# A one-core decoder layer: load order, width of a context operand, engines of four small steps, and all instruction orders changed

## The edit

- Loads: `cT` is built four times over on the host, so that one transfer writes all 128 partitions; 4 of its 16 tiles are loaded, then `w13` (one semaphore for each half, the gate weights split among them), then the other 12 tiles, then `vB`. Half of the selector is cleared on chip, no longer loaded.
- The context parts: the scaling of `cT` and its masked copy go from POOL to ACT (the mask is folded into a column of scales, `low_inv`); the subtraction stays on POOL.
- The gate: the scores from tanh go from DVE to ACT, the square of the gate from DVE to POOL. Its factor 4 goes away, and constants elsewhere (0.25 and 2.0) make up for it.
- The lists of DVE, ACT, POOL and PE are in a new order, with other turns for the work done once.

```diff
             sp.dma_start(x_all[:, HEAD_TILES:], x[:, HEAD_TILES:]).then_inc(ld_x[1], 16)
-            sp.dma_start(select[:], sel).then_inc(ld_sel, 16)
-            for slot in range(4):
-                sp.dma_start(cT[slot * 32:(slot + 1) * 32].rearrange("p t n -> p (t n)"), ctx_t).then_inc(ld_ctxt, 16)
-            sp.dma_start(vB[:].rearrange("p t b q h d -> p (t b q h d)"), ctx_v).then_inc(ld_ctxv, 16)
+            sp.dma_start(select[0:4 * XP], sel).then_inc(ld_sel, 16)
+
+            def load_context(part, tiles):
+                sp.dma_start(cT[:, tiles], ctx_t[:, tiles]).then_inc(ld_ctxt[part], 16)
+
+            load_context(0, slice(0, CTX_TILES))
             for kc in range(KC):
...
-            sp.dma_start(w13[:, :, (2 * NE + 2) * P:], gate).then_inc(ld_ffn13, 16)
+                sp.dma_start(w13[:, kc, (2 * NE + 2) * P:], gate[:, kc]).then_inc(ld_ffn13[kc], 16)
+            load_context(1, slice(CTX_TILES, ntiles))
+            sp.dma_start(vB[:].rearrange("p t b q h d -> p (t b q h d)"), ctx_v).then_inc(ld_ctxv, 16)
...
             V.memset(ones[:], 1.0).then_inc(set_up, 1)
+            V.memset(select[4 * XP:], 0)
...
+                if part == 1:
+                    V.tensor_scalar(low_inv[:], peak_inv[:, ntiles:], cst[:, C_LOW:C_LOW + 1], None, ALU.mult).then_inc(c_low, 1)
...
-            def gate_scores(t):
-                dve.wait_ge(gate_th, at(t, gate_th, 1))
-                V.tensor_scalar(scores, tanh_g[:], 0.25, 0.25, ALU.mult, ALU.add).then_inc(route, 1)
...
-            def gate_powers(t):
-
-                dve.wait_ge(s_ready, at(t, s_ready, 1))
-                V.scalar_tensor_tensor(out=gate_s[:, 1], in0=gate_s[:, 0], scalar=4.0, in1=gate_s[:, 0],
-                                       op0=ALU.mult, op1=ALU.mult).then_inc(sh_ready, 1)
...
             def high_part_w13(n):
                 kc, cols = chunk13[n]
-                act.wait_ge(ld_ffn13, LOADS13)
+                act.wait_ge(ld_ffn13[kc], LOADS13)
                 S.copy(w13h[:, kc, cols], w13[:, kc, cols]).then_inc(w13_hi, 1)
...
+            def scale_context(t):
+
+                if t == 0:
+                    act.wait_ge(c_low, 1)
+                if t in (0, CTX_TILES):
+                    act.wait_ge(ld_ctxt[t // CTX_TILES], 16)
+                if t > 0:
+                    act.wait_ge(c_ready, at(t, c_ready, 0))
+                S.activation(cn[:], cT[:, t], ACT.Copy, scale=peak_inv[:, ntiles + t:ntiles + t + 1]).then_inc(c_half, 1)
+
+            def context_high(t):
+                S.activation(c_hi[:], cT[:, t], ACT.Copy, scale=low_inv[:, t:t + 1]).then_inc(c_half, 1)
...
+            def gate_scores(t):
+                act.wait_ge(gate_th, at(t, gate_th, 1))
+                S.activation(scores, tanh_g[:], ACT.Copy, scale=0.25, bias=0.25).then_inc(gate_sc, 1)
...
             def context_parts(t):
 
-                if t == 0:
-                    pool.wait_ge(ld_cst, 16)
-                    pool.wait_ge(ld_ctxt, 64)
-                    pool.wait_ge(peak_chain, 2)
+                pool.wait_ge(c_half, at(t, c_half, 2))
                 if t > 0:
                     pool.wait_ge(cs_ready, at(t, cs_ready, 0))
-                inv = peak_inv[:, ntiles + t:ntiles + t + 1]
-                G.tensor_scalar(cn[:], cT[:, t], inv, None, ALU.mult).then_inc(c_scaled, 1)
-                pool.wait_ge(c_scaled, at(t, c_scaled, 1))
-                G.tensor_tensor(c_hi[:], cn[:], cst[:, C_LOW:C_LOW + 1].broadcast_to([P, HID]), ALU.mult).then_inc(c_half, 1)
-                pool.wait_ge(c_half, at(t, c_half, 1))
                 G.tensor_tensor(c_part[:], cn[:], c_hi[:], ALU.subtract).then_inc(c_ready, 1)
+
+            def square_scores(t):
+                pool.wait_ge(s_ready, at(t, s_ready, 1))
+                if t > 0:
+                    pool.wait_ge(h_ready, at(t, h_ready, 0))
+                G.tensor_tensor(gate_s[:, 1], gate_s[:, 0], gate_s[:, 0], ALU.mult).then_inc(sh_ready, 1)
...
-            run(dve, turn, 4, 5)
+            run(dve, turn, 2, 6)
...
-            run(act, turn, 4, 5)
+            run(act, turn, 2, 7)
...
-            run(pool, turn, 3, 6)
+            run(pool, turn, 2, 7)
...
-            run(pe, turn, 4, 6)
+            run(pe, turn, 3, 6)
```

More of the change, by code:

```diff
@@ L34 @@
 WCHUNK = 4
+CTX_TILES = 4
 HEAD_TILES = 2
@@ L172, in decoder_layer @@
         cn = sb("cn", [P, HID])
+        low_inv = sb("low_inv", [P, ntiles])
         c_hi = sb("c_hi", [P, HID], F16)
@@ L214, in decoder_layer @@
         ACC = bank("ACC")
-        ld_att, ld_ffn13, ld_ffn2, ld_cst = [sem(f"ld_att{k}") for k in range(4)], sem("ld_ffn13"), sem("ld_ffn2"), sem("ld_cst")
+        ld_att, ld_ffn13, ld_ffn2, ld_cst = [sem(f"ld_att{k}") for k in range(4)], [sem(f"ld_ffn13_{k}") for k in range(KC)], sem("ld_ffn2"), sem("ld_cst")
         ld_x, ld_ctx, ld_ctxv = [sem("ld_x0"), sem("ld_x1")], sem("ld_ctx"), sem("ld_ctxv")
@@ L679, in residual_c, with turn @@
                     dve.wait_ge(y_ready, at(t, y_ready, 0))
-                V.scalar_tensor_tensor(out=resC[:], in0=ACC[:, 0:HID], scalar=0.5, in1=x2[:, t % 2],
+                V.scalar_tensor_tensor(out=resC[:], in0=ACC[:, 0:HID], scalar=2.0, in1=x2[:, t % 2],
                                        op0=ALU.mult, op1=ALU.add).then_inc(resC_ready, 1)
-            def turn(i, t0, t1, t2, t3, t4):
-                if i == 5:
+            def turn(i, t0, t1, t2, t3, t4, t5):
+                if i == 3:
+                    peaks_tiles(1)
+                if t4 is not None:
+                    h_low(t4, 0)
+                if t2 is not None:
+                    mean_variance(t2, stA, bnA, varA_ready)
+                if t4 is not None:
+                    times_up(t4, 1)
+                if i == 2:
+                    ternary(1)
+                if t5 is not None:
+                    residual_c(t5)
+                if i == 5:
+                    low_part_w13(2)
+                if i == 3:
+                    peaks_tiles(2)
+                    peaks_rest_scales()
+                if t1 is not None:
+                    mask_k(t1)
+                if t5 is not None:
+                    sums(t5, stC, resC, resC_ready, bnC)
+                if t4 is not None:
+                    gated(t4, 2)
+                if t3 is not None:
+                    denominators_b(t3)
+                if i == 4:
+                    low_part_w13(0)
+                if i == 3:
                     peak_maxima(1)
-                if i == 6:
-                    low_part_w13(1)
                 if t3 is not None:
@@ L691, in turn @@
                     h_low(t4, 1)
+                if i == 1:
+                    weight_scales(0)
+                    ternary(0)
+                if t4 is not None:
                     times_up(t4, 2)
@@ L694, in turn @@
                     maxima_a(t1, 0)
[L695 to L705, removed]
+                if i == 4:
+                    v_scales(1)
                 if t1 is not None:
@@ L709, in turn @@
                     low_maxima_a(t1)
+                if t3 is not None:
+                    sums(t3, stB, resB, resB_ready, bnB)
+                if i == 2:
+                    weight_scales(1)
+                    peak_maxima(0)
+                if i == 3:
+                    score_scale()
+                if i == 2:
+                    ternary(2)
+                if t3 is not None:
+                    mean_variance(t3, stB, bnB, varB_ready)
+                if i == 4:
+                    low_part_w13(1)
@@ new lines, in turn @@
+                if i == 3:
+                    head_exponent_scales()
+                if t4 is not None:
+                    gated(t4, 3)
+                if i == 3:
+                    peak_scales_rest()
+                if i == 1:
+                    peaks_head()
+                if t4 is not None:
+                    times_up(t4, 3)
+                if i == 5:
+                    low_part_w13(3)
+                if t4 is not None:
+                    h_low(t4, 2)
+                if t2 is not None:
+                    maxima_b(t2, 0)
@@ L710, in turn @@
                 if t4 is not None:
                     gated(t4, 4)
-                    h_low(t4, 3)
-                if i == 4:
-                    peak_scales_head()
+                if t2 is not None:
+                    maxima_b(t2, 1)
+                if i == 2:
+                    v_scales(0)
                 if t4 is not None:
                     times_up(t4, 4)
-                if i == 5:
-                    head_exponent_scales()
+                if t3 is not None:
+                    x_low(t3)
@@ L719, in turn @@
+                if t5 is not None:
+                    mean_variance(t5, stC, bnC, varC_ready)
                 if t2 is not None:
[L720 to L726, removed]
+                    maxima_b(t2, 2)
                 if i == 3:
-                    ternary(2)
-                if t2 is not None:
-                    maxima_b(t2, 1)
```

(223 more changed lines are left out.)

100 lines of the change are left out of this document (24 added, 76 removed).

## The program it belongs to

```python
x = _layernorm(x + _L0_attn_ref(x, w_q, w_k, w_v, w_o))      # bitlinear q, k, v, o; rope; softmax
x = _layernorm(x + _L0_xattn_ref(x, ctx_512, ctx_512))       # softmax(q k / sqrt(8)) v
...
def _L0_ffn_ref(x, gate_w, w1, w2, w3, ws1, ws2, ws3):
    scores = sigmoid(xf @ gate_w.T)
    top_scores, sel_idx = top_k(scores, 2)
    for k in range(2):
        xs = xf * top_scores[:, k][:, None]
        h = silu(einsum('td,ehd->teh', xs, w1)) * einsum('td,ehd->teh', xs, w3)
        routed = routed + einsum('teh,te,edh->td', h, one_hot(sel_idx[:, k]), w2)
    shared = silu(xf @ ws1.T) * (xf @ ws3.T) @ ws2.T
    return shared + routed
x = _layernorm(x + _L0_ffn_ref(x, ...))
```

## The kernel as it stood

| | |
|---|---|
| time, median of 3 runs | 414.79 us (414.4 to 414.96) |
| profiled execution | 415.32 us, its span 413.4 us |
| PE busy | 362.7 us (88%) |
| DVE busy | 339.4 us (82%) |
| ACT busy | 274.5 us (66%) |
| POOL busy | 186.8 us (45%) |
| chain that ended last, by engine | PE 56%, DVE 18%, issue 7%, ACT 2%, POOL 2% |
| DMA | 14.35 MB; engines about 90% busy in the first four of 40 slices |

### Profiler output for the unedited kernel

How to read it: one execution, slowest core, us unless ns; L and a number is a source line. 1 busy time by engine, 2 the same in 40 slices (tenths; PEclk the granted TensorE clock), 3 DMA queues, 4 the chain that set the end, 5 groups by cost and what they waited for, 6 DMA issues and landing times.

```text
span 413.4 us, 13713 instructions
## 1 busy us (share of the span) xinstructions
PE 362.7 (88%) x5243; PEld 307.4 (74%) x5258; DVE 339.4 (82%) x1031; ACT 274.5 (66%) x654; POOL 186.8 (45%) x363
## 2 busy tenths in 40 slices
PE   0371667999999999999999999999999999999993
PEld 0260456788888888888888888888888888887872
DVE  5973775698989898989989898989798989977672
ACT  2333774777778687778677777777777868574541
POOL 1431735774545464554636363635354536331211
PEclk9999996899999999999999999999999999999997
DMA  8997000000000000000000000000000000000000
GB/s 289 287 273 254 0 2 2 3 2 2 15 3 15 2 4 15 2 15 3 16 2 15 2 16 2 15 2 15 4 14 2 12 6 2 14 4 14 15 4 23
DMA packets 7249, 14.35 MB, mean 35 GB/s; under 512 B 912, under 2 KB 5776, under 8 KB 6672
## 3 DMA queue, kind: packets, MB, share of 16 engines
q1 hardware_dynamic: 7184, 13.47, 10.5%
HBM read 11.37 MB, written 2.10 MB: 33 GB/s over the span
## 4 chain that ended last, share of the span: by engine, by line
PE 56%; DVE 18%; issue 7%; ACT 2%; POOL 2%; DVEq 0%; POOLq 0%; ACTq 0%
PE UP L1444 15%; PE ACC L1465 13%; PE PB L1383 4%; PE PA L1342 3%; PE TR L1452 3%; DVE cs L566 3%; PE PB L1400 2%; PE PB L1402 2%; DVE gate_s L640 2%; PE PB L1370 2%; DVE ug L648 2%; PE PA L1331 2%; PE PA L1329 2%; DVE resA L556 2%; DVE attB L594 1%
## 5 line engine op out<-in xcount | busy, mean ns | idle before, releaser
L1010 ACT ACTIVATE th<-UP,gate_s 128x128 f32<-128x128 f32 x128 | 39.6, 361 | 30.7 <-PE UP L1444 30.5
L572 DVE TENSOR_REDUCE mB<-PB 128x8 f32<-128x512 f32 x64 | 42.3, 683 | 12.6 <-PE PB L1383 12.5
L1444 PE MATMUL UP<-w13h,xTh 128*128 128x512 f32 (+1 forms) x160 | 51.9, 405 | 0.2 <-DVE xTl L600 0.2
L969 ACT ACTIVATE probsB<-PB,b_scale 128x512 f32<-128x512 f32 x64 | 44.3, 693 | 9.3 <-PE PB L1402 9.1
L1171 POOL TENSOR_TENSOR rope<-rope_c,rope_s 128x256 f32<-128x256 f32 x16 | 12.8, 797 | 78.5 <-DVE rope_s L493 78.5
L1465 PE MATMUL ACC<-w2h,hTh 128*128 128x256 f32 x144 | 45.9, 319 | 1.1 <-DVE hTl L673 1.1
L1444 PE MATMUL UP<-w13h,xTl 128*128 128x512 f32 (+1 forms) x160 | 46.6, 372 | 0.0
L1444 PE MATMUL UP<-w13l,xTh 128*128 128x512 f32 (+1 forms) x160 | 46.4, 371 | 0.0
L1465 PE MATMUL ACC<-w2l,hTh 128*128 128x256 f32 x144 | 40.3, 280 | 0.0
L1465 PE MATMUL ACC<-w2h,hTl 128*128 128x256 f32 x144 | 40.2, 279 | 0.0
L665 DVE SCALAR_TENSOR_TENSOR hh<-UP,gate_s,ug 128x128 f32<-128x128 f32 x128 | 38.7, 344 | 0.6
(11 more groups left out here) (162 smaller groups left out, 1069.1 us busy)
## 6 DMA issues: line engine op xcount, KB each, us to landing
cT<-ctx_t SPq DMA_DIRECT2D x4, 512.0 KB, 16.8
w<-w SPq DMA_DIRECT2D x4, 512.0 KB, 15.6
out<-y SPq DMA_DIRECT2D x16, 128.0 KB, 1.7
x_all<-x SPq DMA_DIRECT2D x1, 1792.0 KB, 9.5
vB<-ctx_v SPq DMA_DIRECT2D x1, 1152.0 KB, 22.2
w2f<-w SPq DMA_DIRECT2D x1, 1024.0 KB, 5.7
select<-sel SPq DMA_DIRECT2D x1, 768.0 KB, 12.3
c_all<-ctx SPq DMA_DIRECT2D x1, 512.0 KB, 5.6
```

The costliest lines, as they stand in the source:

```text
L572: V.tensor_reduce(mB[:, k * 8:k * 8 + 8], heads(PB[k % 2][:], SEQ), axis=AX.X, op=ALU.max).then_inc(mB_done, 1)
L969: S.activation(probsB[:, 4 * k:4 * k + 4].rearrange("p h t -> p (h t)"), PB[k % 2][:], ACT.Exp, scale=b_scale[:, t:t + 1]).then_inc(probsB ...
L1010: last = S.activation(th[:, k, e * P:(e + 1) * P], UP[k][:, e * P:(e + 1) * P], ACT.Tanh, scale=gate_s[:, 0, ex:ex + 1] if n else 0.5)
L1444: last = T.matmul(UP[m % 2][:, 0:w_], a[:, t % 2, k], (w13h, w13l)[w][:, k, first:first + w_], start=(n == 0), stop=(n == 5))
```

## Forecast, written ahead of the run

The prediction took a load to set the pace while the pipeline fills and PE to bound the middle of the run. It summed 414.8 - 6 (start) - 3.5 (middle) to about 405 us, between 397 and 412.

## Measured

Faster: a run takes 3.1% less time than it did.

The changed kernel takes 401.85 us (400.76 to 402.63), the kernel before 414.6 us in the same comparison: ratio 0.9689, 95% interval 0.9662 to 0.9715. It is 12.75 us faster; the forecast was 9.8 us. The profiled spans fell from 413.4 to 399.0 us; the profiled execution of the changed kernel is the fastest of its four (400.76 us), so that the spans lie further apart than the medians.

What follows compares the result with a forecast made beforehand.

Steps and rivals of the forecast that it cites:

- The start: While the pipeline fills: up weights land some 10 us sooner, removing about 6 of 7.4 us before the first tile's rounding.
- The middle: In about 14 full turns, where PE bounds: moved steps and new orders give 0.2 to 0.3 us a turn, 3 to 4 us.
- The 1.05 us a tile taken off DVE: Gate steps in the full turns: moving them takes 0.17 and 0.88 us a tile off DVE.
- The end: The end of the run: should stay as it is.
- The other side: Full turns: new orders make PE wait 0.7 us more in each of 14, losing 10 us, near 419 us; slower 0.11.

## Afterwards

### Why the prediction came out nearly right, with its middle mis-sized

The forecast was 405 us, and 401.85 us was measured. Most of the gain comes from the new orders of the instructions: put on top of the new loads, with all steps left on their old engines, they take 10.0 us off (410.88 to 400.92 us). The new loads alone take off 4.8 us (415.67 to 410.88 us). The steps moved to other engines take off 2.3 us under the old orders and nothing that can be measured under the new ones (400.92 us with them put back, 401.85 us with them moved, intervals overlapping).

- **The start, forecast at 6 us: right in its cause.** The profile before showed ACT waiting 5.85 us for the last piece of the up weights, ahead of the first tile's rounding in its list. With the new loads alone the wait is gone, and the first attention residual starts at 35.6 us instead of 41.5. Of these 5.9 us the next step gives back 1.3, as the second tile had used the standstill; 4.8 us reach the end. The last piece of the up weights landed at 25.5 us instead of 37.9; which of the edits to the loads brings how much was not tried. The kernel with all changes starts its first residual at 34.7 us: the first split of up weights was also moved from 32 us, just ahead of the rounding, to 22 us.
- **The middle, forecast at 0.2 to 0.3 us a turn and 3 to 4 us in all: mis-sized.** The step from tile to tile went from 21.83 to 21.35 us, 0.48 us; the last 13 steps together became 5.7 us shorter. The second step, still in the start, went from 22.2 to 20.2 us under the new orders, which also put the work done once into other turns; which of the two did it was not tried. The reading behind the forecast was that PE alone bounds the middle and, with 0.56 us idle in 50, had little to give. It passed over the chain that ended last, which lay on DVE for 18% of the span. And the idle column understates the waits: 49.44 of 50 us busy in a step of 21.83 us are 21.6 us of busy time, 49.90 of 50 in 21.35 us are 21.3 us, with the same matmuls. Part of what counted as busy was waiting under the modelled ends of the matmuls before it. The distance between starts shows it: around the scores of attention A it was 1.01 us a step, and 0.57 in two kernels in which PE no longer waited for the normalisation of attention B there (0.47 in the changed kernel). Of these 0.44 us the profile showed 2.7 us in eleven steps, or 0.25 a step, as idle.
- **The 1.05 us a tile taken off DVE were counted as help: wrong beside the new orders.** Together with the context parts moved to ACT they did help under the old orders, by 2.3 us. The square of the gate took 0.88 us where 0.16 is its shortest, because it ran beside a POOL operation and ended with it (213.47 and 213.45 us, rows below). That is waiting, not work. In the new orders other DVE operations stand beside POOL's, and DVE is as busy as before: 45.1 of 50 us before, 45.8 after. With the moved steps back on DVE it is 48.0, and the time is the same, since PE's list sets the step by then (85% of the chain that ended last).
- **The end, forecast unchanged:** 49.1 us from the last residual to the end of the span before, 48.4 after.
- **The other side, new orders that make PE wait more and end near 419 us,** did not come in this kernel, but the danger was real. With the new loads and one step of DVE's list moved (the normalisation of attention B ahead of the mask of k), the time was 415.26 us, where the loads alone gave 410.88: the wait for the one was gone, and PE waited for the other.

What sets the step before is a ring through two in-order lists: the residual of A, then 7.0 us of DVE's list up to the normalisation of attention B, then PE's transposition of x1 and 14.6 us of PE's list up to the output projection, and again the residual. That it binds is shown by two edits on top of the new loads. With scores and a down block moved ahead of that transposition in PE's list, and nothing else, the step fell from 21.83 to 21.65 us and the chain that ended last ran in the middle over PE alone. With the gate steps and the context parts on their new engines, and the lists otherwise the old ones, it fell to 21.59 us. In both, PE's waits for the normalisation of B are gone and the distance around the scores of A is 0.46 us shorter, close to the 0.48 us a step of the whole change; but 0.2 to 0.3 us came back at other places of PE's list.

That the ring explains the whole gain is not shown: the first of these edits gave 1.6 us of the 10.0. The changed kernel's step is 0.30 us shorter than with that edit, though the profile shows PE waiting for nothing in either. The new list of PE puts other matmuls behind each other, and some kinds take longer to the next start than before (the last products of the down blocks 1.25 us a step, 1.07 before), others less (the transposition of x2 0.17, 0.35 before). Whether these 0.30 us are waits hidden under the modelled ends or the cost of which matmuls stand side by side stays open, and so does what each of the four lists brings.

In the new lists PE has more to do in the time in which DVE goes through its part of the ring: one more group of exponents of B, the first down block and the second half of the scores of A stand between output projection and transposition of x1.

### What to carry to other kernels

Where several engines walk through fixed lists beside each other, the idle share of the busiest engine does not bound what a new order can give: compare the distance between the starts of its instructions with what the same instructions take where nothing is waited for, and count the records first, as one that is missing leaves its time to its neighbour. Taking a step off an engine pays only where the chain goes through that engine's list; here the moved steps gave 2.3 us of time under the old orders, and 2.2 us of DVE in 50 were worth nothing once PE's list was free of it. And moving one step ahead in a list pushes another back, so each such edit has to be timed: of two here, one lost 4.4 us and one gained 1.6.

### What the runs showed of the hardware

Some DVE operations wait for POOL. Before, the square of the gate (DVE) ran beside the subtraction of the low parts of q and k (POOL), and both end within 0.02 us of each other. Timelines of DVE and POOL before:

```profile
212.59 0.88 DVE L640 SCALAR_TENSOR_TENSOR gate_s<-gate_s 128x8 f32<-128x8 f32 x1
...
212.28 1.17 POOL L1176 TENSOR_TENSOR qk_parts<-rope,qk_parts 128x512 f16<-128x512 f32 x1 [0.84 <-ACT qk_parts L887]
```

The four masked copies of the context take 0.87 us in all before, when that POOL operation is over, and 1.84 us after, where it starts amid them. Timelines after:

```profile
224.43 1.84 DVE L577 TENSOR_SCALAR cs<-c_part,cst 128x256 f16<-128x256 f16 x4
...
224.64 1.16 POOL L1197 TENSOR_TENSOR qk_parts<-rope,qk_parts 128x512 f16<-128x512 f32 x1 [0.57 <-ACT qk_parts L886]
```

The same four copies by themselves (count: shortest, median, longest ns):

```profile
L577 DVE TENSOR_SCALAR cs<-c_part,cst x4: 274/278/1256, 224.4 to 226.0; 128x256 f16<-128x256 f16 x4
```

The Trainium skill, "SBUF — State Buffer", section "SBUF: two separate sides", says that DVE and GpSimd share one pair of ports under an exclusive lock, which the first to start holds for its whole instruction, against DVE operations in a two-port mode or, where the GpSimd operation reads SBUF, with two SBUF inputs. The rows of the square, which reads two operands in SBUF, agree: 0.72 us of waiting. Those of the copies agree in that one of them is blocked until POOL is done: the second takes 1.26 us and the other three 0.27 to 0.28, in all 0.97 us more than before. Which mode the copies ran in the trace does not tell, and the record of the second starts 0.01 us ahead of POOL's, so that who was first is not shown. The new orders did not remove this waiting; they put it where PE does not wait for it.
